# Reordering transfers, sums and column additions around the wo stage of a graph-attention kernel

## What was changed

Three orders change, and no computation. On GpSimd the additions into `wsum` stand between the products `wa_prod`, each behind the product of the same row group, instead of behind all eight. On ScalarE the loads of wo tiles 1, 2 and 3 are issued earlier (tile 1 right after the evacuation of tile 19, tile 2 ahead of the second group of exponentials, tile 3 behind that group), and three `add_up` stand ahead of the copy of transposed probabilities 1 and 3, the fourth ahead of the second v2 copy, in place of one. On VectorE the product of row group 2 stands ahead of the transposition of tile 25 instead of behind the `evacuate_oT(0)` that follows it.

```diff
@@ gpsimd
                 nc.gpsimd.tensor_tensor(wa_prod[:, k % 2, :], w_cols[:, k, :], gat_a_all[:, 1, :], ALU.mult
                                         ).then_inc(wa_prod_ready, 1)
-            link(nc.gpsimd.tensor_tensor(wsum[:, :], w_cols[:, 0, 0:3 * P], w_cols[:, 1, 0:3 * P], ALU.add))
-            for k in range(2, KC):
-                ins = nc.gpsimd.tensor_tensor(wsum[:, :], wsum[:, :], w_cols[:, k, 0:3 * P], ALU.add)
+                if k == 0:
+                    continue
+                first = w_cols[:, 0, 0:3 * P] if k == 1 else wsum[:, :]
+                ins = nc.gpsimd.tensor_tensor(wsum[:, :], first, w_cols[:, k, 0:3 * P], ALU.add)
                 if k < KC - 1:
                     link(ins)
                 else:
@@ scalar
             for tile in range(T_WIV):
                 evacuate(tile, tile)
-                if tile + 6 <= T_WO:
-                    load(act, tile + 6, ODD_BANDS)
+                load(act, tile + 6, ODD_BANDS)
...
             exps(0)
-            load(act, T_WO + 1, ODD_BANDS)
+            load(act, T_WO + 2, ODD_BANDS)
             exps(2)
+            load(act, T_WO + 3, ODD_BANDS)
             evacuate_probsT((0, 2))
-            load(act, T_WO + 2, ODD_BANDS)
             evacuate_v2(0)
             exps(1)
             exps(3)
-            load(act, T_WO + 3, ODD_BANDS)
-            add_up(0)
+            for k in range(3):
+                add_up(k)
             evacuate_probsT((1, 3))
+            add_up(3)
             evacuate_v2(1)
-            for k in range(1, KC):
+            for k in range(4, KC):
                 add_up(k)
@@ vector
                 if tile == 24:
                     invert_rowsums(0)
                     divide_mix(0)
+                    products_with_a((2,))
                 if tile == 25:
                     evacuate_oT(0)
-                    products_with_a((2, 3))
+                    products_with_a((3,))
```

## What the kernel has to compute

```python
# layer 0: attention over all pairs, masked by edge type
q, k, v = x @ wq.T + bq, x @ wk.T + bk, x @ wv.T + bv
q2 = heads(q @ wiq.T + biq); k2 = heads(k @ wik.T + bik); v2 = heads(v @ wiv.T + biv)   # 16 heads of 64
attn = softmax(einsum('hnd,hmd->hnm', q2, k2) * scale + mask)
x = layernorm(x + concat(attn @ v2) @ wo.T + bo)
# layer 1: GAT on the edge list
h = x @ W
al, ar = h @ a[0, :d], h @ a[0, d:]
e = exp(-leaky_relu(al[src] + ar[dst], 0.1))
h_prime = segment_sum(e * h[dst], src) / (segment_sum(e, src) + eps)
out = layernorm(x + elu(h_prime))
```

## Baseline

| | |
|---|---|
| median of 3 runs | 154.78 us (154.37 to 156.58) |
| the profiled execution | 154.78 us, span 153.0 us |
| TensorE busy | 140.2 us, 92% |
| VectorE busy | 118.1 us, 77% |
| GpSimd busy | 60.8 us, 40% |
| ScalarE busy | 51.1 us, 33% |
| transferred | 35.68 MB, mean 233 GB/s |

### Its profile

How to read it: one execution, slowest core, us unless ns; L and a number is a source line. 1 busy time by engine, 2 the same in 40 slices (tenths; PEclk the granted TensorE clock), 3 DMA queues, 4 the chain that set the end, 5 groups by cost and what they waited for, 6 DMA issues and landing times.

```text
span 153.0 us, 3070 instructions
## 1 busy us (share of the span) xinstructions
PE 140.2 (92%) x1171; PEld 130.3 (85%) x1171; DVE 118.1 (77%) x238; ACT 51.1 (33%) x155; POOL 60.8 (40%) x57
## 2 busy tenths in 40 slices
PE   5989899999999999999999998999995799899930
PEld 5979899999999999999999995788995798777720
DVE  0454686899999926859889998999999994764372
ACT  3201112385955350121102105657634430043320
POOL 6992000999702076000000009102599999600010
PEclk9999999999999999999999999999999999999996
DMA  5999999999999999999999999999900000000003
GB/s 124 280 303 328 345 347 346 345 348 345 349 319 304 337 340 344 345 343 346 343 344 344 345 344 315 293 279 279 191 0 4 0 0 0 0 4 0 0 0 103
DMA packets 40223, 35.68 MB, mean 233 GB/s; under 512 B 2808, under 2 KB 39888, under 8 KB 40080
## 3 DMA queue, kind: packets, MB, share of 16 engines
q1 hardware_dynamic: 19936, 17.37, 39.3%
q10 hardware_dynamic: 19712, 16.98, 37.8%
q0 software_dynamic: 560, 1.13, 2.2%
HBM read 35.08 MB, written 0.39 MB: 232 GB/s over the span
## 4 chain that ended last, share of the span: by engine, by line
PE 46%; POOL 15%; DVE 13%; issue 13%; DMA 7%; ACTq 3%; ACT 1%; POOLq 0%; DVEq 0%
PE acc L833 33%; POOL wa_prod L380 9%; PE wide L847 7%; DMA raw<-in_L_gnn_wq 7%; DVE wt L557 6%; POOL wsum L384 4%; ACTq L269 2%; DVE probs L606 2%; PE misc L859 1%; POOL wsum L382 1%; PE wide L893 1%; DVE latest L581 1%; PE acc L917 1%; PE misc L952 1%; PE misc L869 1%
## 5 line engine op out<-in xcount | busy, mean ns | idle before, releaser
L557 DVE STREAM_TRANSPOSE wt<-raw 128x1024 f32<-128x1024 f32 x56 | 66.0, 1219 | 13.8 <-DMA raw<-in_L_gnn_wq 6.2
L833 PE MATMUL acc<-xT,wt 128*128 128x96 f32 x384 | 45.2, 277 | 1.1 <-DVE wt L557 1.1
L833 PEld LDWEIGHTS acc<-xT,wt 128*128 128x128 f32 x384 | 43.6, 192 | 1.9 <-DVE wt L557 0.9
L380 POOL TENSOR_TENSOR wa_prod<-gat_w_sb,gat_a_all 128x1024 f32<-128x1024 f32 x8 | 20.8, 2622 | 43.4 <-DMA gat_w_sb<-in_L_gnn_W 32.0
L940 PE MATMUL misc<-qT,wt 128*128 128x96 f32 x128 | 15.3, 277 | 2.5 <-DVE wt L557 1.6
L940 PEld LDWEIGHTS misc<-qT,wt 128*128 128x128 f32 x128 | 14.7, 192 | 3.0 <-DVE wt L557 1.8
L847 PE MATMUL wide<-wt,vT 128*96 128x256 f32 x64 | 14.8, 381 | 0.5 <-DVE wt L557 0.5
L833 PE MATMUL acc<-kT,wt 128*128 128x96 f32 x128 | 15.1, 276 | 0.0
L833 PEld LDWEIGHTS acc<-kT,wt 128*128 128x128 f32 x128 | 14.6, 192 | 0.0
L833 PE MATMUL acc<-qT,wt 128*128 128x96 f32 x128 | 14.5, 276 | 0.0
L833 PEld LDWEIGHTS acc<-qT,wt 128*128 128x128 f32 x128 | 14.4, 192 | 0.1
(11 more groups left out here) (152 smaller groups left out, 167.4 us busy)
## 6 DMA issues: line engine op xcount, KB each, us to landing
raw<-in_L_gnn_wk SPq DMA_DIRECT2D x8, 256.0 KB, 12.7
raw<-in_L_gnn_wk ACTq DMA_DIRECT2D x8, 256.0 KB, 13.3
raw<-in_L_gnn_wiq SPq DMA_DIRECT2D x8, 256.0 KB, 11.5
raw<-in_L_gnn_wiq ACTq DMA_DIRECT2D x8, 256.0 KB, 11.3
raw<-in_L_gnn_wik SPq DMA_DIRECT2D x8, 256.0 KB, 12.2
raw<-in_L_gnn_wik ACTq DMA_DIRECT2D x8, 256.0 KB, 9.8
gat_w_sb<-in_L_gnn_W SPq DMA_DIRECT2D x8, 256.0 KB, 11.9
raw<-in_L_gnn_wv SPq DMA_DIRECT2D x8, 256.0 KB, 11.8
```

The source lines that it names most:

```text
L380: nc.gpsimd.tensor_tensor(wa_prod[:, k % 2, :], w_cols[:, k, :], gat_a_all[:, 1, :], ALU.mult).then_inc(wa_prod_ready, 1)
L557: nc.vector.transpose(o, i).then_inc(wt_ready, 1)
L833: last = nc.tensor.matmul(acc[turn % 2][:, j * N:(j + 1) * N], wt[:, slot, k * TR + j * P:k * TR + (j + 1) * P], rhs[:, k, :], start=(k == ...
```

## On the chip

Slower: a run takes 4.9% more time than it did.

| | before | after |
|---|---|---|
| median of runs taken together | 155.68 us (4 runs, 154.37 to 156.64) | 163.26 us (4 runs, 162.85 to 163.59) |
| ratio | | 1.049, 95% interval 1.039 to 1.059 |
| profiled execution's span | 153.0 us | 161.2 us |
| mean granted clock of TensorE | 0.991 | 0.963 |
| TensorE, VectorE, GpSimd busy | 140.2, 118.1, 60.8 us | 144.9, 115.8, 62.0 us |

The kernel is slower by 4.9%, some 7.6 us. TensorE is busy 4.7 us longer with the same 1171 products: part of the loss is slower work, not waiting. The page after shows where, in its 40 slices (4.03 us each): the granted clock falls around 101 to 105 us and again from 117 to 125 us. Ratios here leave out executions that took over 1.5% longer than the fastest of the same kernel.

A forecast was written before the change was run, and what follows sets the result against it. Nearly gapless VectorE and TensorE, full DMA and ScalarE held by issues bound the stretch; the last products with wo set the tail. 154.8 + 3.1 (delay) - 0.7 (power's gain) = 157.2 us, range 153.9 to 160.0.

The forecast's parts named there:

- Issues hold ScalarE, and loads moved ahead of exponentials delay them by about 3 us: ScalarE's early wo loads: four issues per tile, about 3.3 us, put the last exponentials about 3 us later, near 107.5 us.
- The first products with wo move by 5.5 us, 3 us of it by the loads and the rest by the sums: Copy of probabilities 1 and 3, then TensorE's first wo products (107.79 us before): late exponentials plus three sums, about 5.5 us.
- TensorE's slack of about 2.4 us absorbs part, so 3.1 us reach the last products with wo: TensorE's waits of 1.61 and 0.8 us absorb part of the delay; some 3.1 us reach the products that set the tail.
- TensorE's speed was taken as constant: TensorE's products behind the delays: the forecast's sum has no term for a changed clock.
- GpSimd's interleaving gives 0.65 us: GpSimd's additions fill waits, so the variance's power, started at 131.98 us before, no longer queues: about 0.65 us gained.
- VectorE's moved product takes nothing off: On VectorE, one product moved ahead of a transposition: no gain.
- The alternative in which the queue takes the issues without holding ScalarE (154.1 us): ScalarE's early issues cost nothing, as with the shortest of 0.318 us; only the power's gain stays: 154.1 us; no separate chance.

## Afterwards

### Why the prediction had the direction right and the size wrong

The forecast was a kernel slower by 2.4 us; it was slower by 7.6 us. The main cause of the 4.9% is ScalarE's new order, and in it the earlier loads: as the only change they made the kernel 2.9% slower, about 4.5 us. With ScalarE's whole order put back and everything else left changed, the kernel was 0.9% slower than before. Added one after the other, the early loads gave 2.9%, GpSimd's interleaving with VectorE's moved product 4.5%, and the early row sums 4.9%. The last step is smaller than the intervals, and the parts act on one another, so they aren't shares.

- **Issues hold ScalarE, and loads moved ahead of exponentials delay them by about 3 us.** Right. The exponentials of groups 1 and 3 and their accumulator reads ended at 107.9 us instead of 104.4 us, 3.4 us later. DMA had been busy to nine tenths throughout and finished within about a microsecond of the time before: nothing waited for these tiles, so issuing them earlier could bring nothing. The Trainium skill, "DMA: Bandwidth & Descriptors", section "Issuing engines are not separate DMA queues", says that issuing from several engines saves only the issuing sequencer's time, which is usually small beside the transfer. This trace agrees: the data came hardly sooner, and a wo load issued by ScalarE took 0.94 us in the median to issue, against 8.4 us from issue to landing. What it cost was the work of ScalarE behind it.
- **The first products with wo move by 5.5 us, 3 us of it by the loads and the rest by the sums.** They moved by 6.4 us (107.79 to 114.21 us), close, but in part by luck. With the early loads alone they had already moved by 5.1 us, to 112.89 us. In the changed kernel the late exponentials left TensorE a gap of 2.57 us; behind it, with the granted clock at 0.50 from 102 to 104 us, sixteen products took 5.01 us instead of 3.62 us; the first mixing of heads started 4.9 us later; and VectorE, which had been busy for 9.93 of the 10 us from 100 to 110 us, waited 4.49 us for it. The sums added some 1.3 us, as the third of them waited 2.25 us for a product of GpSimd that took 3.11 us, not 2.0 us.
- **TensorE's slack of about 2.4 us absorbs part, so 3.1 us reach the last products with wo.** This is the step that failed: they came 8.9 us later. Slack was used up (TensorE's waits of 1.61 and 0.86 us are gone), but two terms that the sum put at nothing came on top. First, the fourth sum stands ahead of the second v2 copy, and the prediction followed only the first three sums. That copy, and with it the second mixing of heads, waited for the fourth of GpSimd's products (3.33 us), and TensorE stood for 1.9 us. The mixing started 8.5 us later than before. Second, the clock behind this gap, some 3.4 us: the mixing took 2.56 us instead of 1.50 us and forty products 6.95 us instead of 4.66 us. Together 6.4 + 1.9 + 3.4 us, less some 2.8 us of slack, are the 8.9 us. With the fourth sum alone put behind the copy the kernel gained 1.6 points, about 2.5 us; the mixing started 0.7 us sooner, and the rest of the gain is the clock that then stayed up. Nor is the slack always there: TensorE spent it waiting for VectorE, and with the early loads as the only change VectorE was as late as the rest, the two waits were still 1.08 and 0.86 us, and the last products came 4.5 us later.
- **TensorE's speed was taken as constant.** It wasn't. Behind a gap of 2.6 us at 98 to 101 us, and again behind gaps of 1.4 and 1.9 us at 113 to 118 us, the granted clock was 0.50 of full speed, 1.2 GHz instead of 2.4 GHz. Forty products took 6.95 us; with spare products in the gaps, and no wait taken away, they took 4.66 us, and the kernel fell from 4.9% to 3.1% over before: about 2.8 us of the loss, roughly. The Trainium skill, "TensorE: Matmul & The Clock Gate", section "What's actually happening", says that a gate sets the clock by how busy the engine has recently been and knows just the two rates; the rows agree (whole stretches at 0.50 or at 1.00, a mean between them only where it changes), and so does the run with the gaps filled.
- **GpSimd's interleaving gives 0.65 us.** The wait that it was to remove did go: the power started 0.7 us behind the end of its operand before, and follows it at once after. But with ScalarE as before, the interleaving and VectorE's moved product together cost 0.9%. The additions between the products put off the last row sum, from 125.4 us to 129.7 us, and the statistics wait for that: VectorE stood for 3.62 us, TensorE for 2.3 us. On top of the early loads the same two changes cost more, 4.5% against 2.9% (the intervals, 1.038 to 1.052 and 1.020 to 1.038, just touch), with the same 3.62 us of waiting and half-rate products behind it. The prediction priced the wait that the move ends, and not the one that it makes.
- **VectorE's moved product takes nothing off.** Not tested alone. Together with the interleaving, TensorE's last products with wo ended 1.8 us earlier; the wait for the row sum took it back.
- **The alternative in which the queue takes the issues without holding ScalarE (154.1 us)** is ruled out: from the first exponentials to the first sum ScalarE stood 3.97, 2.39 and 1.94 us in "issue", 8.3 us in all, where it had stood 4.7 us. That its queue was full is the likely reason; no run changes it.

How much the early sums cost without the early loads stays open: with the loads put back the runs spread from 155.3 to 160.5 us. The early sums are no pure loss: with them put back and the loads still early, the second mixing was early again, but the kernel was still 4.5% slower, as the chain of GpSimd's products and ScalarE's sums then ended last.

### What to carry to other kernels

An engine that issues transfers while DMA is busy throughout can be held by them although its busy row is low: look for "issue" ahead of its instructions, and put loads that nobody waits for behind the work that somebody does. When calls are moved in one engine's order, follow every later call of it to whoever waits, here a copy behind the fourth sum, and do this for the wait that a move makes as well as for the one that it ends. A wait of one engine is slack only if the engine that it waits for isn't delayed by the same change. And where TensorE carries the path, a gap can cost more than itself: price what follows at half the clock too, or fill the gap.

### What the hardware showed that I had not expected

- The clock can cost as much as the waits. A gap of 2.57 us, and gaps of 1.40 and 1.91 us close together, which the kernel before didn't have, brought TensorE to 0.50 for some 3 to 7 us; its own gap of 1.61 us at 115 us had not. The length of the gap doesn't decide it alone: behind a like gap of 2.3 us ahead of the sum of the row sums, the kernel with ScalarE's order put back kept 1.00 in its profile (18 products in 3.06 us), and the one with the sums alone put back had 0.50 (4.74 us).
- The same GpSimd product of 128x1024 took 2.00 us with VectorE transposing or idle, and up to 3.40 us where VectorE ran its own product of two SBUF operands beside it; that one took 1.18 us alone and up to 3.25 us beside GpSimd. The changed kernel's timeline has both in one place:

```profile
128.76 3.21 POOL L380 TENSOR_TENSOR wa_prod<-gat_w_sb,gat_a_all 128x1024 f32<-128x1024 f32 x1
...
129.80 3.25 DVE L637 SCALAR_TENSOR_TENSOR scratch<-gat_w_sb,gat_a_all 128x1024 f32<-128x1024 f32 x1
```

The Trainium skill, "GPSIMD Engine Reference", section "Key points", has GpSimd share its SBUF interfaces with VectorE and contend with VectorE's instructions of two SBUF inputs. These rows agree.
